# Soft-rope attention: the causal corner zeroed by GpSimd after the exponential instead of masked by TensorE before it

## The edit

TensorE no longer adds the mask to the transposed scores; the score matmuls close their accumulation themselves. After each exponential GpSimd sets the part of the corner where the key lies after the query to zero, one select of 128 partitions x (2 x 128) elements for each key tile, four in a round. The weighted sums wait for these selects instead of the exponentials. The cosine products, eight in one place before, are put into four consecutive parts, two in each. The masks of the maxima products stay.

```diff
 MAX_DONE = (2, 3, 4)
+CUT_DONE = (1, 2, 4)
 WHEN = { ...
-        "sines": (-9, 2), "node cosines": (-6, 0), ...
+        "sines": (-9, 2), "weighted cosines 0": (-9, 2), "weighted cosines 1": (-8, 0), "weighted cosines 2": (-8, 1), "weighted cosines 3": (-8, 2),
+         "node cosines": (-6, 0), ...
 # TensorE, scores
-                                pe.matmul(o, k[rows, p, P * j + 64 * half:P * j + 64 * half + 64], q[rows, p, P * j:SEQ],
-                                          start=True, stop=False, skip_group_check=True)
-                        for e in TWO:
-                            for half in TWO:
-                                rows = slice(64 * e, 64 * e + 64)
-                                o = ps[64 * half:64 * half + 64, S0 + e, off:off + 64 * half + 64]
-                                last = pe.matmul(o, ident_b[rows, rows], mask[rows, 1, half, 0:64 * half + 64], start=False, stop=True, skip_group_check=True)
+                                last = pe.matmul(o, k[rows, p, P * j + 64 * half:P * j + 64 * half + 64], q[rows, p, P * j:SEQ],
+                                                 start=True, stop=True, skip_group_check=True)
 # TensorE, weighted
-                    pe.wait_ge(S["E_sb"], 3 * g + c + 1)
+                    pe.wait_ge(S["E_cut"], TILES * g + CUT_DONE[c])
 # GpSimd
+                zero = pool.to_reg(0.0)
...
-                        for n, f in enumerate((3, 0, 1, 2)):
+                    for n, f in enumerate((3, 0, 1, 2)):
+                        b = batch_at(f"weighted cosines {n}", r, part)
+                        if b is not None:
                             pool.wait_ge(S["G_sb"], FREQS * b + n + 1)
                             pool.tensor_tensor(V[:, f, :], G[:, f, :], pnext[:], ALU.mult).then_inc(S["V_sb"], 1)
                             pool.wait_ge(S["parts_sb"], 3 * (b + 1))
                             pool.tensor_tensor(U[:, f, :], G[:, f, :], phere[:], ALU.mult).then_inc(S["U_sb"], 1)
+                    s = pair_at(r - S_LAG)
+                    if s is not None:
+                        pool.wait_ge(S["E_sb"], 3 * s + part + 1)
+                        for j, _ in T_CHUNKS[part]:
+                            corner = E[s % 2][:, :, E_OFF[j]:E_OFF[j] + P]
+                            pool.affine_select(corner, corner, [[0, 2], [1, P]], ALU.is_ge, zero, base=0, channel_multiplier=-1).then_inc(S["E_cut"], 1)
                     g = pair_at(r - 1)
                     if part == 2 and g is not None:      # v2 of pair r - 1 follows
```

More of the change, by code:

```diff
@@ L157 @@
 MAX_DONE = (2, 3, 4)
+CUT_DONE = (1, 2, 4)
 WHEN = {"load x": (-16, 0), "turn x": (-15, 0), "values 0": (-15, 1), "values 1": (-15, 2), "node max": (-14, 0), "node sums": (-14, 1),
         "turn probs": (-11, 0), "positions": (-11, 1), "turns": (-10, 0), "round turns": (-10, 1), "parts": (-10, 1),
-        "angle 0": (-10, 2), "angle 1": (-9, 0), "angle 2": (-9, 1), "sines": (-9, 2), "node cosines": (-6, 0), "cosine": (-6, 1), "sine": (-6, 2),
+        "angle 0": (-10, 2), "angle 1": (-9, 0), "angle 2": (-9, 1), "sines": (-9, 2), "weighted cosines 0": (-9, 2), "weighted cosines 1": (-8, 0), "weighted cosines 2": (-8, 1), "weighted cosines 3": (-8, 2),
+         "node cosines": (-6, 0), "cosine": (-6, 1), "sine": (-6, 2),
         "q 0": (-5, 1), "q 1": (-5, 2), "k 0": (-4, 0), "k 1": (-4, 2), "high q": (-4, 0), "mid q": (-4, 1), "high k": (-3, 0), "mid k": (-3, 1),
@@ L213, in soft_rope_attention @@
             split_sb split_kept packed0 packed1 packed2 packed3 s_ps max_sb mS_sb mT_ps mT_sb max_in0 max_in1 max_in2 max_in3
-            Pq_in0 Pq_in1 v2_sb sT_ps E_sb pv_ps Ot_sb den_ps num_ps lnd_sb rd_sb aT_sb yc_ps yc_sb sq_sb var_ps lnv_sb rs_sb x1_sb stored0 stored1
+            Pq_in0 Pq_in1 v2_sb sT_ps E_sb E_cut pv_ps Ot_sb den_ps num_ps lnd_sb rd_sb aT_sb yc_ps yc_sb sq_sb var_ps lnv_sb rs_sb x1_sb stored0 stored1
             order""", "a")
```

## The computation

```python
node_probs = softmax(logits)                          # b, h, s, 4 nodes
expected_pos = cumsum(node_probs, axis=2) - node_probs
cos = cos_c[pf] + frac * (cos_c[pc] - cos_c[pf])      # sin alike
cos_w = einsum('bhsk,bhskd->bhsd', node_probs, cos)
q_r = q * cos_w + rotate_half(q) * sin_w              # k alike
scores = einsum('bhid,bhjd->bhij', q_r, k_r) * SCALE
scores = scores + log(einsum('bhik,bhjk->bhij', node_probs, node_probs) + 1e-08)
scores = where(causal, scores, -inf)
out = einsum('bhij,bhjd->bhid', softmax(scores), v)
```

## The kernel as it stood

| | before |
|---|---|
| median of 3 runs | 1506.25 us |
| profiled execution | 1507.0 us, span 1505.1 us |
| TensorE matmul busy | 1234.3 us (82%), 15981 matmuls |
| VectorE busy | 902.7 us (60%) |
| ScalarE busy | 676.8 us (45%) |
| GpSimd busy | 592.0 us (39%), 662 instructions |
| mean granted TensorE clock | 0.915 |
| TensorE busy in 420 to 480 us | 52.18 of 60 us |
| GpSimd busy in 420 to 480 us | 22.47 of 60 us |

### Its profile

One profiled execution on the slowest core, in us unless ns is written; L12 is line 12 of the kernel. 1 busy time (PEld: TensorE's weight loads), 2 busy tenths in 40 slices (PEclk: granted clock), 3 DMA queues, 4 the chain that ended last, 5 costly groups with the idle time before them and its releaser, 6 DMA issues. The chain is left out here.

```text
span 1505.1 us, 38046 instructions
## 1 busy us (share of the span) xinstructions
PE 1234.3 (82%) x15981; PEld 661.5 (44%) x15981; DVE 902.7 (60%) x1451; ACT 676.8 (45%) x1054; POOL 592.0 (39%) x662
## 2 busy tenths in 40 slices
PE   3477989888898988357899999999999999999851
PEld 2233333333343333124556555556555555566511
DVE  5477758586666663056666566665666656665316
ACT  2225554655555555123454445454455544554320
POOL 3645444444435220237444543344433543343000
PEclk8768989999898999779999999999999999999975
DMA  1224334151523421321101111011101111011013
GB/s 54 72 54 100 87 62 102 35 112 25 112 59 78 96 46 25 121 55 43 41 9 41 47 48 41 15 41 48 48 23 27 48 48 47 5 38 41 21 58 120
DMA packets 64515, 82.49 MB, mean 55 GB/s; under 512 B 9906, under 2 KB 48092, under 8 KB 63324
## 3 DMA queue, kind: packets, MB, share of 16 engines
q1 hardware_dynamic: 55776, 75.49, 20.4%
q10 hardware_dynamic: 8572, 4.59, 1.1%
HBM read 42.87 MB, written 22.02 MB: 43 GB/s over the span
## 5 line engine op out<-in xcount | busy, mean ns | idle before, releaser
L1493 POOL TENSOR_TENSOR b_W<-b_W,b_rot 128x512 f32<-128x512 f32 x128 | 160.3, 1273 | 337.0 <-DVE b_rot L1420 337.0
L543 DVE TENSOR_REDUCE a_mN<-a_ps 128x2 f32<-128x256 f32 (+3 forms) x256 | 204.3, 820 | 129.3 <-PE a_ps L345 128.7
L661 ACT ACTIVATE a_E<-a_ps 128x768 f32<-128x768 f32 (+1 forms) x192 | 168.8, 879 | 181.9 <-PE a_ps L369 180.5
L383 PE MATMUL a_ps<-a_E,a_v 128*36 128x512 f32 (+3 forms) x1024 | 183.9, 460 | 31.6 <-DVE a_Ot L563 25.0
L1154 PE MATMUL b_ps<-b_w_qkv,b_hT 128*128 128x512 f32 x384 | 186.9, 622 | 6.0 <-DMA b_hT<-xs 4.5
L1419 DVE TENSOR_TENSOR b_W<-b_ps,b_tab 128x512 f32<-128x512 f32 x128 | 87.9, 686 | 155.1 <-ACT b_sq L1296 155.1
L1288 ACT ACTIVATE b_E<-b_ps 128x512 f32<-128x512 f32 x128 | 69.4, 595 | 206.2 <-PE b_ps L1122 206.0
L1456 POOL TENSOR_TENSOR b_W<-b_W,b_rn 128x512 f32<-128x512 f32 x128 | 129.9, 1042 | 2.4
L1117 PE MATMUL b_ps<-b_QT,b_KT 64*64 64x128 f32 (+1 forms) x2048 | 107.4, 298 | 0.0
L1083 PE MATMUL b_ps<-b_v_even,b_E 128*64 128x65 f32 x1024 | 76.4, 230 | 37.2 <-DVE b_mN L1370 36.8
L1154 PEld LDWEIGHTS b_ps<-b_w_qkv,b_hT 128*128 128x128 f32 x384 | 69.7, 196 | 80.0 <-issue 65.0
(11 more groups left out here) (183 smaller groups left out, 2650.3 us busy)
## 6 DMA issues: line engine op xcount, KB each, us to landing
a_Pq<-kept_probs SPq DMA_DIRECT2D x128, 72.0 KB
b_v_even<-b_v SPq DMA_DIRECT2D x16, 520.0 KB, 5.0
b_v_even<-b_v SPq DMA_DIRECT2D x16, 390.0 KB, 6.3
split_rows<-a_s SPq DMA_DIRECT2D x16, 384.0 KB, 3.3
a_q<-split_rows SPq DMA_DIRECT2D x32, 192.0 KB, 4.7
a_k<-split_rows SPq DMA_DIRECT2D x32, 192.0 KB, 6.2
split_rows<-a_s SPq DMA_DIRECT2D x16, 256.0 KB, 2.9
b_xT<-xs SPq DMA_DIRECT2D x16, 256.0 KB, 2.9
```

What stands on the lines that cost most here:

```text
L383: last = pe.matmul(ps[64 * e:64 * e + NODES * AUG, PV, P * j:SEQ], v2[:, j, at:at + NODES * AUG], E[g % 2][:, e, E_OFF[j]:E_OFF[j] + E_COL ...
L543: dve.tensor_reduce(mN[G_ % 2][:, i, 2 * pp:2 * pp + 2], ps[:, first:first + 2, off:off + P * i + P], AX_X, ALU.max).then_inc(S["max_sb"], 1)
L661: act.activation(E[g % 2][:, :, CHUNK_OFF[c]:CHUNK_OFF[c] + n], ps[:, S0:S0 + 2, 0:n], ACT.Exp, scale=SCALE_A).then_inc(S["E_sb"], 1)
L1493: pool.tensor_tensor(w, w, r, ALU.add).then_inc(S["add_sb"], 1)
```

## Timing with the edit

| | before | after |
|---|---|---|
| median of 6 runs | 1506.2 us | 1517.36 us |
| range | 1501.06 to 1507.11 | 1512.89 to 1522.65 |
| profiled execution | 1507.0 us, span 1505.1 | 1516.38 us, span 1514.7 |
| TensorE matmuls | 15981 | 14957 |

What follows compares the result with a forecast made beforehand. The prediction took TensorE to set the pace in the attention stage, at 8.3 to 8.4 us a round. Its terms, 20 + 3 - 10, made 13 us slower: 1518 us, range 1499 to 1542 us.

Steps and rivals of the forecast that it cites:

- two large terms: In the attention stage: 20 us lost as ScalarE and TensorE stand longer in five batches, against 10 us saved on mask matmuls.
- The select's price: On GpSimd: one select of 128x256 was taken as 0.65 us, four making 2.6 us a round.
- The wait in five sequences: ScalarE, and TensorE with it, stands about 3.9 us longer for v2 in each of five batches: 20 us.
- Late selects: In the other batches the last pair of selects comes perhaps 1.5 us late for the weighted sums: 3 us more.
- The masks: On TensorE: a group of four mask matmuls delays it by 0.04 us; four groups in 64 rounds save 10 us.
- The pieces: On GpSimd: spreading the cosine products does not help, since none of them passes behind the awaited product; no size given.

## Afterwards

### Why the prediction was right, and where its terms were off

The forecast was 1518 us, range 1499 to 1542, slower with a chance of 0.68; measured were 1517.36 us. The main cause is the one that was named. GpSimd works in program order, and the product v2 (the weighted values) of each sequence's last pair had come to stand behind six selects as well as behind the cosine products. ScalarE may copy the logits of a later sequence only when that product is done, and TensorE needs the copies and the exponentials behind them. In the changed kernel ScalarE waited 16.4 us for v2 in five sequences, against 5.8 us before. With v2 moved ahead of the selects and nothing else changed these waits were gone and the kernel took 1496.62 us, 1.3% less.

The mechanism was right. That the total came within 1 us is luck, since its two large terms were both too large and cancel in part:

- **The select's price was too high.** It was taken as 0.65 us, from a tensor_scalar of its size and a product of twice its size; it measured 0.422 us. The six selects ahead of v2 are then 2.5 us, not 3.9, and in the sequence looked at v2 ended 2.2 us later.
- **The wait in five sequences.** The count of five was right. It was forecast at 3.9 us more each, 20 us in all; ScalarE's wait grew from 5.8 to 16.4 us, 10.6 us, and TensorE's for the copies from 2.6 to 13.3 us, 10.7 us. That is about half of the forecast.
- **The clock was left out.** From 112 us to the end of the attention stage TensorE was at half clock for 69.4 us instead of 58.0; half of the difference, 5.7 us, is time lost (an estimate, taking half clock to do half the work). The Trainium skill, page "TensorE: Matmul & The Clock Gate", section "Terms", reckons the penalty in the same way, as the throttled time times one minus the ratio; by that rule it is the same 5.7 us, and the trace agrees as far as one product shows it, 1.95 us against 1.18 us. But this is not the price of the five waits. After three of them TensorE did fall to half clock for about 3.4 us, yet the five sequences that hold them have 44.4 us at half clock in both kernels, and grew by 6.6 us all the same (340.20 to 346.84). The extra half clock lies mostly behind them, 17.0 us against 6.8. How much of it the change causes is open: with the cosine products in four places and nothing else changed it was 47.8 us in the stage, 10 us less than before, with no shorter waits. With v2 moved ahead it was 47.8 us too, and about 8.5 of the 17.7 us that the five sequences gained by that move are the clock's.
- **Late selects.** Forecast at 3 us for the other sequences. TensorE's waits for selects are 18.7 us, but its idle time ahead of the weighted sums rose only from 31.6 to 35.6 us, 4.0 us, as the waits for VectorE's product fell from 25.0 us to 16.9 us. A kernel whose weighted sums waited for no select, while each select waited for the one before it, was not faster (1521.15 us).
- **The masks.** 10 us were forecast, from 0.04 us a group. At equal clock they measured 0.5 to 1.0 us in eight rounds, 4 to 8 us. In whole kernels it was 5 us where v2 had been moved ahead too, and nothing where it had not: with the masks alone left out the kernel took 1506.13 us (ratio 1.0028), at a mean granted clock of 0.913 instead of 0.919.
- **The pieces.** That spreading the products does not help was right: with the cosine products in four places and nothing else changed the kernel took 1503.27 us, ratio 1.0002.

The measured terms without the clock give 10.7 + 4.0 less 4 to 8, so 7 to 11 us slower; with 5.7 us for the clock they give 12 to 16 us. Measured were 11.2 us. The terms come from single executions, so how much of the loss is the clock isn't settled by this.

What stays open: the changed kernel with v2 first is 8 us faster than the kernel before (ratio 0.9951, 0.9929 to 0.9972). The kernel before with v2 first, without the masks and with the cosine products in one place, had 0.997 (0.9957 to 0.9983). So the masks account for most of the 8 us; the last 0.2% is not clear of noise, and the mean granted clock of those runs was 0.920 against 0.916, which alone could make it (an estimate: 0.004 of 1500 us is 6 us).

### What to carry to other kernels

When work is given to an engine that is half idle, look in its program order for the next result that another engine waits for. Here six selects put it off by 2.2 us, although GpSimd was idle for half of the span, and ScalarE waited 2.1 us longer each time; moving that one result forward was worth 1.3%. The same move in the kernel without selects, where the wait was 5.8 us in all, was worth nothing. Compare the granted clock of equal stretches before crediting or blaming matmuls that were taken out: its part (9 us by estimate, with the masks gone) can be as large as the saving. A clock printed with two digits can hide that two stretches are equal, and a difference over a whole stage can lie away from the waits that one would blame for it. A wait with a new name is no loss by itself: 18.7 us of waits for selects stood where 8 us of them had been waits for VectorE.

### What the runs showed of the hardware

An affine select of 128x256 float32 in place took 0.422 us on GpSimd, under half of the tensor_scalar of 128x256 (0.95 us).

VectorE's time for the same operation depends on what GpSimd does beside it. Before, three tensor_scalars of 128x512 (L625) ran beside GpSimd's fr, pnext and phere; with selects in GpSimd's queue these came later, beside the rounding that follows on VectorE (L628 before, L625 changed). The groups of VectorE in 110 to 600 us, before and then changed:

```profile
L625 DVE TENSOR_SCALAR a_kk<-a_pn,a_cols 128x512 f32<-128x512 f32 x18 | 19.9, 1107 | 0.4
...
L628 DVE TENSOR_SCALAR a_kk<-a_kk 128x1536 f32<-128x1536 f32 x6 | 6.3, 1044 | 0.0
```

```profile
L625 DVE TENSOR_SCALAR a_kk<-a_kk 128x1536 f32<-128x1536 f32 x6 | 10.4, 1734 | 0.0
L622 DVE TENSOR_SCALAR a_kk<-a_pn,a_cols 128x512 f32<-128x512 f32 x18 | 9.4, 522 | 0.4
```

The same three operations take 522 ns instead of 1107 ns each, while the following rounding takes 1734 instead of 1044 ns: 26.2 us together before, 19.8 us after. The Trainium skill, page "SBUF — State Buffer", section "Who interferes with whom", says that a tensor_scalar in a two-port mode and a GpSimd operation hold a shared pair of ports in turn, one of them waiting until the other ends; these rows agree with that, as VectorE's operation is slow where GpSimd's stands beside it. The products that follow on VectorE took 26.5 us instead of 24.8 us, so 4.7 us of these 6.4 us remain. No run shows that they make the kernel faster.
